# Transfers and groupings of the filling steps in another order, and the output projection ahead of the key projection in every step

## The diff under test

In the filling steps the four small loads of the bias columns move from SyncE to ScalarE's queue, ahead of the loads of the mask rows; the row of the value bias goes out behind the spreads of slice 0, and the other weights behind the store of v of slice 0. For t = 1 and 2 both sides of v are loaded ahead of the maxima, and VectorE groups k after the attention and not before the output's residual. In every step with both, `project_o` stands ahead of `key` on TensorE. ScalarE's and VectorE's order in the steady steps is as before.

```diff
@@ SyncE
             load_x(1)
-            for e in range(2):
-                for j in range(2):
-                    sp.dma_start(b_col[...], b_qk...).then_inc(b_loaded, DMA)
             load_w("wv", wv_loaded)
-            sp.dma_start(bv_row[:, :], bv...broadcast_to([P, E])).then_inc(wv_loaded, DMA)
-            for n in ("wo", "wr", "wkk", "wvv"):
-                load_w(n, rest_loaded)
-            for i, a in enumerate((mu_r, mu_k)):
-                sp.dma_start(mu[:, i, :], a).then_inc(rest_loaded, DMA)
-            sp.dma_start(bo_row[:, :], bo...broadcast_to([P, E])).then_inc(rest_loaded, DMA)
...
                     if t == -2:
+                        sp.dma_start(bv_row[:, :], bv...broadcast_to([P, E])).then_inc(wv_loaded, DMA)
                         store_v(p)
+                        for n in ("wo", "wr", "wkk", "wvv"):
+                            load_w(n, rest_loaded)
+                        for i, a in enumerate((mu_r, mu_k)):
+                            sp.dma_start(mu[:, i, :], a).then_inc(rest_loaded, DMA)
+                        sp.dma_start(bo_row[:, :], bo...broadcast_to([P, E])).then_inc(rest_loaded, DMA)
                     if 0 <= r:
-                        load_v(t + 1, (0,))
+                        load_v(t + 1, (0,) if t < 1 else (0, 1))
                         spread_maxima(r)
-                        load_v(t + 1, (1,))
+                        if t < 1:
+                            load_v(t + 1, (1,))
@@ TensorE
                 if attends:
                     score_columns(c)
+                if finishes:
+                    project_o(o)
                 if projects and t not in (1, 2):
                     key(p)
-                if finishes:
-                    project_o(o)
@@ ScalarE
             nc.scalar.activation(first_act[:, :], minus_half[:, :], ACT.Exp).then_inc(tables, 1)
+            for e in range(2):
+                for j in range(2):
+                    act.dma_start(b_col[...], b_qk...).then_inc(b_loaded, DMA)
             act.wait_ge(masked, 2)
@@ VectorE
                     group(r, 0, qp)
-                    if t != 0:
+                    if not 0 <= t < 3:
                         group(r, 1, kp)
                 if finishes:
                     take_o(o)
                 if attends:
                     take_attention(c)
-                if t == 0:
+                if 0 <= t < 3:
                     group(r, 1, kp)
```

More of the change, by code:

```diff
@@ L234, in _ @@
             load_x(1)
-            for e in range(2):
-                for j in range(2):
-                    sp.dma_start(b_col[e * P // 2:(e + 1) * P // 2, j * ECH:(j + 1) * ECH],
-                                 b_qk.rearrange("(p c) x -> p c x", c=ECH)[:, :, j * 2 + e],
-                                 allow_slow_non_contiguous=True).then_inc(b_loaded, DMA)
-            load_w("wv", wv_loaded)
-            sp.dma_start(bv_row[:, :], bv.rearrange("(o f) -> o f", o=1).broadcast_to([P, E])).then_inc(wv_loaded, DMA)
-            for n in ("wo", "wr", "wkk", "wvv"):
-                load_w(n, rest_loaded)
-            for i, a in enumerate((mu_r, mu_k)):
-                sp.dma_start(mu[:, i, :], a).then_inc(rest_loaded, DMA)
-            sp.dma_start(bo_row[:, :], bo.rearrange("(o f) -> o f", o=1).broadcast_to([P, E])).then_inc(rest_loaded, DMA)
+            load_w("wv", wv_loaded)
             for t in range(-2, FULL):
@@ L259, in _ @@
                     if t == -2:
+                        sp.dma_start(bv_row[:, :], bv.rearrange("(o f) -> o f", o=1).broadcast_to([P, E])).then_inc(wv_loaded, DMA)
                         store_v(p)
+                        for n in ("wo", "wr", "wkk", "wvv"):
+                            load_w(n, rest_loaded)
+                        for i, a in enumerate((mu_r, mu_k)):
+                            sp.dma_start(mu[:, i, :], a).then_inc(rest_loaded, DMA)
+                        sp.dma_start(bo_row[:, :], bo.rearrange("(o f) -> o f", o=1).broadcast_to([P, E])).then_inc(rest_loaded, DMA)
                     if 0 <= r:
-                        load_v(t + 1, (0,))
+                        load_v(t + 1, (0,) if t < 1 else (0, 1))
                         spread_maxima(r)
-                        load_v(t + 1, (1,))
+                        if t < 1:
+                            load_v(t + 1, (1,))
                     if t > -2:
@@ L535, in _ @@
             nc.scalar.activation(first_act[:, :], minus_half[:, :], ACT.Exp).then_inc(tables, 1)
+            for e in range(2):
+                for j in range(2):
+                    act.dma_start(b_col[e * P // 2:(e + 1) * P // 2, j * ECH:(j + 1) * ECH],
+                                 b_qk.rearrange("(p c) x -> p c x", c=ECH)[:, :, j * 2 + e],
+                                 allow_slow_non_contiguous=True).then_inc(b_loaded, DMA)
             act.wait_ge(masked, 2)
```

## The computation

```python
def proj(W, b):
    y = jnp.einsum('nse,fe->nsf', x, W) + b
    return y.reshape(n, s, h, d).transpose(0, 2, 1, 3)
Q, K, V = proj(Wq, bq), proj(Wk, bk), proj(Wv, bv)
scores = jnp.einsum('nqhd,nkhd->nhqk', Q, K) * scale
attn = jax.nn.softmax(scores, axis=-1)
out = jnp.einsum('nhql,nlhd->nqhd', attn, V)
out = jnp.einsum('nse,fe->nsf', out.reshape(n, s, e), Wo) + bo
x = layernorm(x + out)

x_prev = shift x by one token, zeros first
xr = mu_r * x + (1.0 - mu_r) * x_prev
xk = mu_k * x + (1.0 - mu_k) * x_prev
r = sigmoid(xr @ W_r.T)
k_act = square(relu(xk @ W_k.T))
x = layernorm(x + r * (k_act @ W_v.T))
```

## Baseline

| what | value |
|---|---|
| time, median of 3 runs | 652.4 us (650.58 to 653.77) |
| profiled execution's own time | 653.02 us |
| its span in the profile | 651.2 us |
| TensorE (PE) busy | 610.3 us, 94% |
| VectorE busy | 394.8 us, 61% |
| ScalarE busy | 262.8 us, 40% |
| GpSimd (POOL) busy | 212.3 us, 33% |
| PE busy from 0 to 20 us, 20 to 40, 40 to 60, 60 to 80, 80 to 100 | 12.36, 15.12, 15.22, 16.21, 18.44 us |
| PE busy from 120 to 600 us | 477.22 of 480 us |
| chain that ended last | PE 86%, SyncE's issues (SPq) 6% |

### Its profile

The page is one execution under the profiler, slowest core; times in us unless marked ns, Lnnn a source line. Parts: engine busy times, 40 slices in busy tenths (PEclk is TensorE's granted clock), DMA queues, the critical chain, the costliest instruction groups (busy, mean ns, idle before and its releaser), DMA issues.

```text
span 651.2 us, 28210 instructions
## 1 busy us (share of the span) xinstructions
PE 610.3 (94%) x12320; PEld 522.5 (80%) x12320; DVE 394.8 (61%) x816; ACT 262.8 (40%) x482; POOL 212.3 (33%) x395
## 2 busy tenths in 40 slices
PE   5878799999999999999999999999999999998883
PEld 4666678888888888888888888888888888887662
DVE  3353456766656577665666766656667665666672
ACT  1222235344344444433444444334443433444432
POOL 0001223334323423343243343433433343244452
PEclk9998899999999999999999999999999999999998
DMA  8553355445445544554445445444544454443102
GB/s 238 112 123 70 77 115 114 103 94 111 96 79 112 113 108 91 110 108 88 89 113 111 106 92 113 101 87 98 115 109 99 96 105 94 85 98 71 36 18 48
DMA packets 199579, 64.24 MB, mean 99 GB/s; under 512 B 144160, under 2 KB 186656, under 8 KB 199456
## 3 DMA queue, kind: packets, MB, share of 16 engines
q1 hardware_dynamic: 199136, 61.39, 44.3%
q10 hardware_dynamic: 320, 1.05, 0.6%
HBM read 27.27 MB, written 16.78 MB: 68 GB/s over the span
## 4 chain that ended last, share of the span: by engine, by line
PE 86%; SPq 6%; issue 2%; DVE 2%; DMA 1%; ACT 1%; POOL 0%; ACTq 0%; POOLq 0%; DVEq 0%
PE bank_b L291 17%; PE bank_a L299 16%; PE s_ps L346 14%; PE s_ps L371 9%; PE bank_a L291 9%; PE bank_b L299 9%; PE bank_c L291 7%; PE bank_c L313 4%; SPq L215 2%; SPq L195 1%; SPq L230 1%; DMA k_raw<-full 1%; DVE maxima L610 1%; PE bank_d L358 1%; SPq L222 1%
## 5 line engine op out<-in xcount | busy, mean ns | idle before, releaser
L610 DVE TENSOR_REDUCE maxima<-s_ps 128x32 f32<-128x2048 f32 x32 | 73.3, 2292 | 124.6 <-PE s_ps L346 124.6
L752 POOL TENSOR_SCALAR var_eps<-mean_var 128x2 f32<-128x2 f32 x64 | 17.9, 279 | 174.9 <-issue 167.5
L371 PEld LDWEIGHTS s_ps<-vp,probs 128*64 128x64 f32 x2048 | 62.7, 138 | 13.9 <-issue 13.3
L495 ACT ACTIVATE probs<-s_ps 128x2048 f32<-128x2048 f32 x32 | 60.3, 1883 | 26.4 <-PE s_ps L346 26.4
L506 ACT ACTIVATE x<-z,shift,rstd 128x256 f32<-128x256 f32 x56 | 30.5, 592 | 97.0 <-POOL shift L757 97.0
L299 PE MATMUL bank_a<-xt,wqk_by_parity 128*128 128x256 f32 x256 | 62.7, 389 | 7.3 <-DVE wqk_by_parity L686 5.6
L371 PE MATMUL s_ps<-vp,probs 128*64 128x34 f32 x2048 | 66.4, 225 | 2.9 <-issue 1.6
L291 PE MATMUL bank_b<-wvv_sb,k_act 128*128 128x256 f32 x256 | 64.1, 381 | 3.1 <-ACT gate_tanh L525 3.1
L291 PE MATMUL bank_a<-wv_sb,xt 128*128 128x256 f32 x256 | 65.6, 400 | 0.8 <-DMA bv_row<-bv 0.8
L299 PE MATMUL bank_b<-xt,wqk_by_parity 128*128 128x256 f32 x256 | 65.8, 400 | 0.0
L346 PEld LDWEIGHTS s_ps<-kp,qp 32*64 32x64 f32 x4096 | 47.7, 131 | 20.2 <-issue 16.6
(11 more groups left out here) (70 smaller groups left out, 935.6 us busy)
## 6 DMA issues: line engine op xcount, KB each, us to landing
xt<-x_t SPq DMA_DIRECT2D x32, 256.0 KB
q_raw<-full SPq DMA_DIRECT2D x128, 64.0 KB
k_raw<-full SPq DMA_DIRECT2D x128, 64.0 KB, 2.9
v_dram<-v_sb SPq DMA_DIRECT2D x32, 256.0 KB, 2.2
vp<-v_dram SPq DMA_DIRECT2D x256, 32.0 KB, 2.7
xrow<-x_tok SPq DMA_DIRECT2D x32, 256.0 KB
y_out<-y SPq DMA_DIRECT2D x32, 256.0 KB
qp<-max_t SPq DMA_DIRECT2D x64, 8.0 KB
```

The costliest lines, as they stand in the source:

```text
L371: mm = nc.tensor.matmul(s_ps[b * SIDE:(b + 1) * SIDE, first:first + SIDES * WIDE], probs[:, u % TILES, u // TILES * 2 + b, :], vp[a % 2][: ...
L495: nc.scalar.activation(probs[:, :, :, :].rearrange("p i g n -> p (i g n)"), s_ps[:, :], ACT.Exp).then_inc(exp_done, 1)
L610: nc.vector.tensor_reduce(maxima[:, :, :], s_ps[:, :].rearrange("p (i g n) -> p i g n", i=TILES, g=IN_TILE), AX.X, ALU.max).then_inc(max_d ...
L752: nc.gpsimd.tensor_scalar(ve[:, :], mv[:, :, 1], EPS, None, ALU.add).then_inc(ready, 1)
```

## On the chip

New time over old: 1.0184, so slower.

The changed kernel takes 664.88 us (median of 4 runs, 662.51 to 667.32), the one before 651.53 us beside it (median of 4, 650.58 to 653.77). The ratio is 1.0184 with a 95% interval of 1.0137 to 1.0231: slower by 1.8%, some 12 to 13 us. The spans in the two traces are 665.4 us and 651.2 us, 14.2 us apart; the traced execution of the changed kernel is the slowest of its four (667.32 us).

The account below looks back on a forecast made before the run. TensorE was taken to bound the kernel from about 100 to 600 us, with SyncE's program-order issues setting data arrival. 652.4 us plus 7 for steady steps plus 5 for the filling gave about 664 us, range 653 to 674.

Parts of the forecast that it names:

- +7 us for the steady steps: Steady steps: about 0.28 us of wait for the maxima left in each of 26 steps, +7 us.
- +5 us for the filling: Filling: later bias row and weight loads ahead of early transfers, partly offset by earlier spreads of slice 0; taken as +5 us.
- TensorE has no gaps in the steady steps, so a new order can't gain there: From about 100 to 600 us: TensorE's matmuls follow without gaps, so a new order can only open a wait.
- The copy of k, and the store of y behind it, slip by 1.72 us: Steady steps: ScalarE's copy of k begins at 295.11 instead of 293.39 us, 1.72 us later, with y's writes behind it.
- The maxima slip 0.79 us: Steady steps: SyncE has 0.93 us of room before the maxima, so they go out 0.79 us later.
- The bias row lands near 18 us: Filling: the row goes out near 15.7 us behind slice 0's spreads and lands near 18, 5 us later.
- The weights now ahead of the transfers of slices 0 and 1 are part of the filling's loss: Filling: seven remaining weight loads now stand ahead of slice 1's spreads and slice 0's maxima; no separate size given.
- formerly issued while SyncE was idle: Filling, before the change: the seven remaining weight loads were issued while SyncE was idle; no separate size given.
- earlier spreads of slice 0 give some back: Filling: slice 0's spreads go out earlier and recover part of the loss; no size given.
- Moving the grouping of k costs about 1 us at t = 1 and gives it back at t = 2: Filling: moving the k grouping costs about 1 us at t=1 and returns about as much at t=2.
- the way to the other side: Faster v loads on SyncE, gapless steady steps, pipeline starting some 2 us earlier: 650 us; chance of faster 0.09.
- The draining steps are as before: End of the kernel: the draining steps are unchanged, with no term in the sum.

## Review

### Why the prediction was right

The time, 664.88 us, is within 1 us of the forecast 664, and the sum had the right two parts, +7 us for the steady steps and +5 us for the filling. Both were mis-sized, in opposite directions (3.76 and 8.38 us in the trace), and 2.0 us came in a step that the sum left out. That the total fits so closely is partly luck.

**The main cause is the late row of the value bias.** In the changed kernel TensorE stood still 6.66 us for it, until 18.63 us, and the score columns of slice 0 started 8.71 us late (36.62 against 27.91), of 14.2 us in the whole span. With that one load put back early in the changed kernel they started at 28.16 us, and the kernel was 0.4% above the one before instead of 1.8%. With that load alone made late in the kernel before they started at 36.10 us, and the kernel was 1.4% above.

The rest of the new filling steps takes back part of this: all filling changes together, without the new order of the projections, cost 0.6%, the late row alone 1.4%. With the row early and the new order kept 0.4% is left, and the new order alone costs 0.8%. By both differences the rest is worth some 0.5 to 0.8%; each is an estimate from two ratios whose intervals are 0.3 to 0.5% wide to either side.

**The second cause is the later store of y**, through SyncE's program order. The output projection ahead of the key projection, alone, made the kernel 0.8% slower and 26 steady steps 7.67 us longer in its trace (of an execution 4.3 us over its median). With ScalarE writing y ahead of its copy of k, and nothing else changed, those steps took 486.77 us against 487.15 before. SyncE was the limit there: in the changed kernel the maxima went out within 0.1 us behind the loads of v in 22 of 26 steps, and in none before.

Point by point:

- "TensorE has no gaps in the steady steps, so a new order can't gain there": right. The 26 steps took 486.8 us at the least in any order, against 487.15 before.
- "The copy of k, and the store of y behind it, slip by 1.72 us": right to the digit; y was stored 7.12 us into a step against 5.40.
- "The maxima slip 0.79 us, their room is 0.51 us, and 0.28 us of wait is left in each of 26 steps, +7 us": the chain was right, the size off. The prediction put the whole 1.72 us on the loads of v. They started only 1.28 us later in the step shown (10.62 us in against 9.34), as the spread of k ahead of them took 2.65 us to issue and not 3.10, and the maxima slipped 0.37 us, within their room. The spread took 2.52 us on average over the 26 steps, and 2.87 before. The cost isn't even: half of the steps stay at 18.70 us, and some take 19 to 20. One of 19.74 us had loads of v of 6.28 us and a wait of 0.97 us for the maxima; the longest, 19.97 us, had loads of only 4.62 us and a gap of 0.75 us that the profile ties to nothing, so not all of the cost is the chain's by the trace. Together the steps cost 3.76 us in the changed kernel's trace. The estimate of 7 is nearer to the trace of the new order alone, 7.67; how long SyncE takes for its issues differs from step to step and from run to run. The new order costs in the filling as well, which the prediction didn't count: alone it put the score columns of slice 4 3.27 us later.
- "The bias row lands near 18 us, 5 us late, and I take +5 us for the filling": the landing was right (18.63), the term too small; it measured 8.4 us at slice 4. Missing was the lower clock behind the wait. After the wait of 6.66 us the granted clock was 0.50, which is 1.2 GHz, until 23.3 us and 0.60 on average from there to 29.4 us, where the kernel before had 1.00 (2.4 GHz). Eight matmuls took 3.78 us against 1.99, and the next eight 3.75 against 1.97. The Trainium skill, "TensorE: Matmul & The Clock Gate", section "What's actually happening", says of this that "the default state is throttled, and activity releases the throttle"; the trace agrees, with 0.50 behind the wait and 1.00 from 29.4 to 45 us, once TensorE had worked on.
- "The weights now ahead of the transfers of slices 0 and 1 are part of the filling's loss": not shown, and the traces point the other way. In the changed kernel TensorE has no wait for the x behind them. With the bias row early they made one of 3.20 us for the x of slice 2, but the score columns of slices 0 and 4 started at 28.16 and 101.73 us. With the weights early too q of slice 0 landed 4.9 us later and those marks were 30.47 and 102.47 us (ratios 1.0039 and 1.0089, whose intervals overlap).
- The weight loads were "formerly issued while SyncE was idle": wrong. ScalarE had written q of slice 0 by 10.37 us, and its spread went out at 12.86, behind the last of them; in the changed kernel it went out at 10.22. This is the "earlier spreads of slice 0 give some back" of the prediction, to which it gave no number.
- "Moving the grouping of k costs about 1 us at t = 1 and gives it back at t = 2": not measured by itself. From slice 2 to slice 4 the new filling steps without the new order of the projections ran 37.87 us, the kernel before 39.32, so the new steps do give something back there.
- "SyncE issues the loads of v faster, and the time ends near 650 us", the way to the other side: the loads took 5.34 us in the step shown, against 5.36, and 5.36 against 5.39 on average over the 26 steps. It didn't happen.
- "The draining steps are as before": right behind slice 31 (0.05 us), but not in the last step of the loop, which took 2.0 us more.

Not settled: 2.0 us of the changed kernel's 14.2 lie in the last step of the loop (19.72 us against 17.71), at a gap of 1.60 us whose cause the profile doesn't name. It was 19.72 us with the filling changes alone as well, but 16.70 in the changed kernel with the bias row put back early, 16.81 with the bias row alone late, 16.69 with the new order of the projections alone, and 22.29 with that order and the store of y late. So no one part of the change makes it by itself. Each of these is one trace; how much the step varies between runs of one kernel isn't known. Moving the store of y behind the store of v on SyncE instead ended the waits for the maxima too, but made most steps 18.85 us (493.59 us for the 26), and what those wait for is open.

### What to carry to other kernels

An engine that issues transfers in program order hands a delay on to all that stand behind. Before something is delayed or moved on it, follow that order to the next thing for which the engine that bounds the kernel waits, and compare the slip with the room in the slowest steps, not in a typical one. A small constant that the first steps wait for (here the row of the bias, 256 numbers) goes out ahead of transfers that themselves wait for results. Before one semaphore is made to stand for two loads, ask which engine needs which: TensorE stood 6.66 us for a row that VectorE adds. A semaphore of its own for the weight was not tried; it would not free all of that time, since the next product into the same bank waits for VectorE's addition. And a wait of TensorE early in the kernel is priced with the lower clock behind it: here 5.6 us of later start became 8.7.

### What the runs showed of the hardware

- The granted clock of TensorE behind an idle stretch: 0.50 after the wait of 6.66 us and after one of 8.77 us, and the same eight matmuls took 3.78 us against 1.99 in both. The sum had no term for it.
- SyncE's time for the same eight loads of v varied: between 4.62 and 6.53 us in steps of the changed kernel and of the one with the new order alone, and the four transfers of k took 2.48 to 3.50 us in steps of the kernel before. The Trainium skill, "DMA: Bandwidth & Descriptors", section "Issuing engines are not separate DMA queues", says that issuing from several engines at once saves only the sequencer's time. That time is what binds here: eight loads held SyncE for 5.34 us and the maxima went out 0.04 us behind them. In the filling the change does use a second one: with the bias columns on ScalarE's queue, SyncE issued the load of wv at 2.39 us and not 5.30. In the steady steps it wasn't tried.
- Early loads that nobody needs yet delayed one that was needed: with the weights issued first, four transfers of q issued at 10.51 us were waited for until 19.39, at a DMA share of 1.07 from 8 to 20 us; with the weights later they were issued at 10.30 and ready by 14.48, at a share of 0.68. This is one trace of each.
- With the store of y issued next to the loads of x most steady steps were 18.85 us and not 18.70, with no wait that the profile ties to a transfer; the cause is open.
